# The number format of the mask product in a neighbourhood attention's scores

## The edit

The mask table and the query-side table become float32r tensors. They are loaded in float32 into two temporary tensors during the layer norm, and GpSimd copies (rounds) them once, in the group norm stage, before it computes the low part of the convolution's weights. The row with the negated scales is written there by GpSimd as well; in the attention VectorE no longer writes it, and TensorE no longer waits for it.

```diff
@@ group_norm
+        side_rounded = s.sem("side_rounded")
             def _(pool):
                 clear_padding(pool, high)
                 clear_padding(pool, low)
+                pool.wait_ge(tables_loaded, 32)
+                for rounded, given in zip(tables_rounded, tables):
+                    last = pool.tensor_copy(rounded[:, :, :], given[:, :, :])
+                last.then_inc(side_rounded, 1)
+                pool.wait_ge(side_rounded, 1)
+                pool.tensor_scalar(tables_rounded[1][0:1, :, :], P("scale", rows=1).rearrange("p (h a) -> p h a", a=1)
+                                   .broadcast_to([1, NH, NQ]), -1.0, None, ALU.mult)
                 pool.wait_ge(weights_split, 1)
                 pool.tensor_tensor(weights_low, weights, weights_high, ALU.subtract)
@@ neighbourhood
-                pe.wait_ge(side_ready, 1)
                 for n in range(UNITS + 2):
...
-                dve.wait_ge(masks_loaded, 32)
-                dve.tensor_scalar(query_side[0:1, :, :], P("scale", rows=1).rearrange("p (h a) -> p h a", a=1)
-                                  .broadcast_to([1, NH, NQ]), -1.0, None, ALU.mult).then_inc(side_ready, 1)
@@ build
-                masks_sb = lsb("masks_sb", [1 + QY + QX, 9, KEYS], BF16)
-                query_side_sb = lsb("query_side_sb", [1 + QY + QX, NH, NQ], BF16)
+                masks_sb = lsb("masks_sb", [1 + QY + QX, 9, KEYS], F32R)
+                query_side_sb = lsb("query_side_sb", [1 + QY + QX, NH, NQ], F32R)
...
+                        wqkv, masks_in, side_in = (given.enter_context(nc.sbuf_tensor(name, shape, F32, side="right")) for name, shape in (
+                            ("wqkv", [128, 27 * C]), ("masks_in", [1 + QY + QX, 9, KEYS]), ("side_in", [1 + QY + QX, NH, NQ])))
@@ _window_masks
-    return (keys.reshape(1 + QY + QX, 9, KEYS).astype("bfloat16"), queries.reshape(1 + QY + QX, NH, NQ).astype("bfloat16"))
+    return (keys.reshape(1 + QY + QX, 9, KEYS), queries.reshape(1 + QY + QX, NH, NQ))
```

More of the change, by code:

```diff
@@ L289, in clear_padding, with group_norm @@
     return last
-def group_norm(nc, P, XN, high, low, full, weights, weights_high, weights_low, weights_loaded):
+def group_norm(nc, P, XN, high, low, full, weights, weights_high, weights_low, weights_loaded, tables, tables_rounded, tables_loaded):
     with Stage(nc, "gn") as s:
@@ L462, in _, with neighbourhood @@
                     scale(1, t)
-def neighbourhood(nc, P, Q, K, V, masks, query_side, masks_loaded, high, low, wout, wout_high, wout_low):
+def neighbourhood(nc, P, Q, K, V, masks, query_side, high, low, wout, wout_high, wout_low):
     STRIPS = B * SPI
@@ L488, in neighbourhood @@
         turned_o = [s.ps(f"turned_o{u}") for u in range(2)]
-        prepared, side_ready, padded, weights_rounded = map(s.sem, ("prepared", "side_ready", "padded", "weights_rounded"))
+        prepared, padded, weights_rounded = map(s.sem, ("prepared", "padded", "weights_rounded"))
         zeroed = [s.sem(f"zeroed{k}") for k in range(2)]
@@ L1883, in build @@
                         ("high", [128, B * PW, PW]), ("low", [128, B * PW, PW]), ("wqkv_high", [128, 9, 3 * C]), ("wqkv_low", [128, 9, 3 * C])))
-                    with nc.sbuf_tensor("wqkv", [128, 27 * C], F32, side="right") as wqkv:
+                    with ExitStack() as given:
+                        wqkv, masks_in, side_in = (given.enter_context(nc.sbuf_tensor(name, shape, F32, side="right")) for name, shape in (
+                            ("wqkv", [128, 27 * C]), ("masks_in", [1 + QY + QX, 9, KEYS]), ("side_in", [1 + QY + QX, NH, NQ])))
                         layer_norm(nc, P, "ln0", X, 1e-6, U, loads=[(wqkv[:, :], wqkv_in, conv_loaded), (flat(wout), wout_in, conv_loaded),
-                                                                    (masks_sb[:, :, :], masks, masks_loaded), (query_side_sb[:, :, :], query_side, masks_loaded)])
+                                                                    (masks_in[:, :, :], masks, masks_loaded), (side_in[:, :, :], query_side, masks_loaded)])
                         with nc.sbuf_tensor("full", [128, ROWS, W], F32, side="right") as full:
-                            group_norm(nc, P, U, high, low, full, wqkv[:, :], flat(wqkv_high), flat(wqkv_low), conv_loaded)
+                            group_norm(nc, P, U, high, low, full, wqkv[:, :], flat(wqkv_high), flat(wqkv_low), conv_loaded,
+                                       (masks_in, side_in), (masks_sb, query_side_sb), masks_loaded)
                     Q, K = (lsb(n, [128, ROWS, W], F32, side="right") for n in ("Q", "K"))
@@ L1892, in build @@
                 wout_high, wout_low = (lsb(n, [128, 9, C], F32R) for n in ("wout_high", "wout_low"))
-                neighbourhood(nc, P, Q, K, U, masks_sb, query_side_sb, masks_loaded, high, low, wout, wout_high, wout_low)
+                neighbourhood(nc, P, Q, K, U, masks_sb, query_side_sb, high, low, wout, wout_high, wout_low)
                 out_conv(nc, P, high, low, wout_high, wout_low, X)
```

## The computation

```python
def na2d(q, k, v, ks):
    ih = jnp.clip(jnp.arange(H) - ks // 2, 0, H - ks)[:, None] + jnp.arange(ks)[None, :]
    iw = jnp.clip(jnp.arange(W) - ks // 2, 0, W - ks)[:, None] + jnp.arange(ks)[None, :]
    kw = k[:, ih][:, :, :, iw]
    vw = v[:, ih][:, :, :, iw]
    logits = jnp.einsum('bxynd,bxiyjnd->bxynij', q, kw)
    a = jax.nn.softmax(logits.reshape(B, H, W, nh, ks * ks), axis=-1)
    ...
    return jnp.einsum('bxynij,bxiyjnd->bxynd', a, vw)
skip = x
h = group_norm(x, gn_w, gn_b)
qkv = conv3x3(h, qkv_w, qkv_b)
...
q = cosine_scale(q, scale)
k = cosine_scale(k, scale)
o = na2d(q, k, v, KS)
```

## Baseline

| | |
|---|---|
| time, median of 3 | 2294.41 us |
| the profiled execution: its own time | 2293.24 us |
| its span in the trace | 2291.5 us |
| TensorE busy | 1836.8 us (80%) |
| VectorE, ScalarE, GpSimd busy | 1071.4, 726.4, 651.5 us |
| mean granted TensorE clock | 0.78 of full speed |
| first score product of the attention starts, last one starts | 265.5 us, 686.5 us |

### One profiled run, no edit

How to read it: one execution, slowest core, us unless ns; L and a number is a source line. 1 busy time by engine, 2 the same in 40 slices (tenths; PEclk the granted TensorE clock), 3 DMA queues, 4 the chain that set the end, 5 groups by cost and what they waited for, 6 DMA issues and landing times. The chain is left out here.

```text
span 2291.5 us, 33494 instructions
## 1 busy us (share of the span) xinstructions
PE 1836.8 (80%) x9550; PEld 1498.7 (65%) x9551; DVE 1071.4 (47%) x3040; ACT 726.4 (32%) x1508; POOL 651.5 (28%) x820
## 2 busy tenths in 40 slices
PE   2999799999999767997589999769647748667772
PEld 1999688888889655775358998647427624444551
DVE  6454322222221484554565564454382486763332
ACT  4111222222220414443344444424261342413330
POOL 1200232232220046775100000057311000067771
PEclk7999755555559658999689999769878869769896
DMA  2000000000000411111300000221200000101124
GB/s 102 1 1 1 8 12 13 11 11 13 12 9 1 193 43 43 51 52 41 83 1 1 0 1 0 114 57 52 67 0 1 0 1 0 43 22 52 52 51 133
DMA packets 64864, 77.41 MB, mean 34 GB/s; under 512 B 11236, under 2 KB 56292, under 8 KB 62960
## 3 DMA queue, kind: packets, MB, share of 16 engines
q1 hardware_dynamic: 51696, 48.81, 7.0%
q0 software_dynamic: 13056, 27.18, 4.5%
HBM read 48.20 MB, written 23.03 MB: 31 GB/s over the span
## 5 line engine op out<-in xcount | busy, mean ns | idle before, releaser
L596 PE MATMUL na_scores<-na_queries,na_keys 128*126 128x192 f32 x576 | 183.0, 454 | 0.0
L1409 PE MATMUL at_mixed<-at_v,at_probs 128*128 128x130 f32 x1296 | 177.3, 276 | 0.0
L1409 PEld LDWEIGHTS at_mixed<-at_v,at_probs 128*128 128x128 f32 x1296 | 173.1, 191 | 4.6
L596 PEld LDWEIGHTS na_scores<-na_queries,na_keys 128*126 128x126 f32 x576 | 136.9, 320 | 32.8 <-issue 32.8
L695 DVE RECIPROCAL na_inv<-na_mixed 96x4 f32<-96x4 f32 x96 | 17.1, 178 | 299.3 <-PE na_mixed L618 299.3
L666 ACT ACTIVATE na_probs<-na_scores 126x384 f32<-126x384 f32 x96 | 47.1, 491 | 339.5 <-PE na_scores L596 339.5
L1454 ACT ACTIVATE at_probs<-at_scores 128x384 f32<-128x384 f32 x216 | 105.6, 492 | 152.6 <-PE at_scores L1424 151.5
L1466 DVE TENSOR_REDUCE at_peaks<-at_sampled 128x1 f32<-128x512 f32 (+1 forms) x180 | 113.2, 636 | 59.3 <-PE at_sampled L1392 59.0
L618 PEld LDWEIGHTS na_mixed<-na_columns,na_probs 126*96 126x96 f32 x768 | 139.9, 281 | 0.0
L618 PE MATMUL na_mixed<-na_columns,na_probs 126*96 126x65 f32 x768 | 137.9, 359 | 0.0
L545 POOL TENSOR_TENSOR na_keys<-K,na_keys 128x252 fp32r<-128x252 f32 x96 | 65.0, 677 | 256.3 <-DVE na_keys L681 256.3
(11 more groups left out here) (528 smaller groups left out, 4409.1 us busy)
## 6 DMA issues: line engine op xcount, KB each, us to landing
store_a<-in_w SPq DMA_DIRECT2D x3, 2048.0 KB, 12.4
biases<-in_bias SPq DMA_DIRECT2D x2, 2560.0 KB, 13.7
na_queries<-na_parts SPq DMA_DIRECT2D x256, 18.0 KB, 1.9
m1c_rows<-targets SPq DMA_DIRECT2D x8, 576.0 KB, 7.7
m7c_rows<-targets SPq DMA_DIRECT2D x8, 576.0 KB, 7.7
store_b<-in_w SPq DMA_DIRECT2D x2, 2048.0 KB, 24.6
tokens<-m1d_rows SPq DMA_DIRECT2D x1, 2376.0 KB, 10.5
tokens<-m3d_rows SPq DMA_DIRECT2D x1, 2376.0 KB, 11.3
```

Of the source, the lines that this page charges most:

```text
L596: last = pe.matmul(target, keys[n % HELD][:, lk, g, :], of(lq), start=False, stop=i == 2)
L1409: last = pe.matmul(mixed[c][:, 0:VC], probs[n % RING][:, c * 128:(c + 1) * 128], v[:, b * KC + n, :], start=n == 0, stop=n == KC - 1)
```

## Forecast, written ahead of the run

TensorE was taken to bound the attention; 0.40 us a unit (2 x 0.08 + 0.14 + 0.10), shaded to 0.36, over 96 units gives 35 us: 2294 - 35 = 2259 us, range 2215 to 2278, the clock case left out.

## Measured

The kernel now needs 0.91% more time.

The changed kernel takes 2316.61 us (median of 10 executions) against 2295.84 us for the kernel before, timed beside it: a ratio of 1.0091, 95% interval 1.0072 to 1.0109. It is 21 us slower; 2259 us was forecast.

A forecast was written before the change was run, and what follows sets the result against it.

The forecast's parts named there:

- What bounds the stage: Attention: TensorE busy throughout 60 us at granted clock 0.50, 1.2 GHz; GpSimd copies and the dropped VectorE operation given nothing.
- The step that failed: Around the mask product: changing between bfloat16 and 32-bit formats costs time; float32r saves 0.40 us a unit, shaded to 0.36.
- a score product's 0.27 us: Mask product in float32r: 0.27 us to the next start instead of 0.35, saving 2 x 0.08 us per unit.
- 0.14 us at the second mask: Three score products before the second mask product: 0.74 us instead of 0.88, saving 0.14 us per unit.
- 0.10 us at the first: Two transposes before the first mask product: 0.35 us instead of 0.45, saving 0.10 us per unit, the softest term.
- The way to slower that was named: 12-row float32r mask product, load not overlapped: some 0.50 us, 192 times 0.15 more, 29 us, 2323 us; slower 0.07.
- The clock: Attention: without bubbles the clock may reach 2.4 GHz, saving up to 190 us, some 2105 us; one chance in six.

## Looking back

### Why the prediction was wrong

**The main cause.** TensorE is busy through the whole attention, so that stage is as long as its stream of products. In it the mask product, 12 rows between products of 96 to 128 rows and run twice in each of 96 units, has a weight load that nothing overlaps, in bfloat16 and in float32r alike. In float32r that load takes 282 ns instead of 176 ns. The 106 ns come 192 times: 20 us, and the stage grew from 421.4 to 441.4 us, the kernel by 21 us. With the mask product cut from 126 to 66 weight columns and its 192 moving columns kept, the load took 178 ns, the product ended 103 ns earlier, and the kernel took 2301.6 us instead of 2316.6: it is the load that costs the time.

**What bounds the stage: right.** The prediction took TensorE at 1.2 GHz as the bound and gave nothing to the copies on GpSimd or to the VectorE operation that goes. The stage starts when it did (265.1 and 265.2 us), and its whole growth is in the mask products.

**The step that failed.** From three score products that take 0.88 us in front of a mask product and 0.74 us in front of a float32 transpose, the prediction concluded that "a change between bfloat16 and the 32-bit formats costs time on either side, one between float32r and float32 none". So in float32r the stalls around the mask product were to go: 0.40 us a unit, shaded to 0.36, or 35 us. These two times were read rightly; the cause put to them was wrong. The mask product differs from its neighbours in two ways, its format and its 12 rows, and the rows of before could not part them. Two runs did: with the tables filled up to 128 rows and left in bfloat16 the stalls went, although the format still changed, and the kernel took 2092.8 us; with 64 rows in float32r they all stayed, at 2320.0 us. In place of the format stands a stall at each step from products of 96 or more rows to one of 64 or 12, and back. Why the rows do it, no row of a trace shows.

**The terms that followed from it.** A mask product was to take a score product's 0.27 us and took 0.45 us; 0.14 us at the second mask and 0.10 us at the first were to be saved and were not. Even the 0.27 us was not a score product's own distance. It was half the distance between the first and the third start of three score products, and the first of them pays for its load too. In the kernel before, the three that start at 606.19 us go on like this (a narrower cut of the same timeline):

```profile
606.51 0.63 PE L596 MATMUL na_scores<-na_queries,na_keys 128*126 128x192 f32 x2
```

The first takes 0.32 us and the second 0.21 ((0.63 - 0.42) for the step to the third). So the stalls were under-read as well as misplaced: without them, with 128 rows in float32r, a unit took 3.70 us at 1.2 GHz where it took 4.43 before, 0.73 us less and not 0.40.

**The way to slower that was named: right.** It said that a 12-row float32r product might not overlap its load either and then take 0.50 us, the kernel 2323 us. It took 0.45 us and 2317 us; the 0.50 was an estimate without a row behind it. The prediction gave slower a chance of 0.07. Its mark was in the trace before: the mask product and its load started together (604.61 us both), and so did the first score product behind it (604.96), while every other product of the unit had its load started ahead of it.

**The clock.** The prediction held that bubbles in the stream might be what keeps a never-idle stage at 1.2 GHz; then the kernel was to come to some 2105 us. The change left the bubbles and the granted clock stayed at 0.50. Where they went it rose within some 5 us of the stage's start: with 128 rows in float32r (2104.4 us), with 128 rows in bfloat16 (2092.8 us), and with no mask product at all (2114.9 us). The last of these rules out that the added rows are needed for it. Not parted are the stalls and the few-row products themselves: every run that had the one had the other. The stage fell from 441 to 234 us with 128 rows in float32r: 90 us of that by the shorter unit at 1.2 GHz (4.64 to 3.70 us, 96 times), the other 117 us by the clock, less what the new waits for the queries took. That 2104.4 meets the 2105 is in part luck: the 2105 counted neither the full stalls nor these waits.

### What to carry to other kernels

Before a small product is given another format, see whether its weight load starts ahead of the product itself. If the two start together, the load is paid in full, and float32r paid about twice as much per column as bfloat16 (1.73 ns against an estimated 0.89). Look then at the rows first: zero rows that make the small product as tall as its neighbours cost no time of their own here (a mask product of 128 rows took 0.21 us, as a score product did) and took 8 to 9% off the whole kernel, more than half of it because the clock rose too.

### What the runs showed of the hardware

- Products of 12 and of 64 rows between taller ones leave 0.17 to 0.23 us without a weight load at each step of the rows; those of 96 and 126 rows do not. Between 64 and 96 nothing was tried.
- A float32r weight column took 1.73 ns at 1.2 GHz, a bfloat16 one about 0.89 ns (an estimate, with the same fixed part for both); the rows made no difference (282 ns with 12, 281 ns with 64).
- A stage in which TensorE's busy rows show no gap (100%) ran for 421 us at a granted clock of 0.50. It rose to 1.00 within some 5 us of the stage's start once the few-row product and the stalls around it were gone.
- With less work the clock can do worse: without the mask product it stood at 0.83 from 400 to 500 us, with 128-row float32r masks at 0.93, and the stage took 243 us against 234. The kernels took 2114.9 and 2104.4 us, 0.920 and 0.918 of the kernel before beside each, with intervals that overlap; against the 128-row bfloat16 kernel (2092.8 us, 0.911) the difference is clear. That the waits for the queries make it is read from the rows and was not tested alone.
